# The last unit of a gated graph network handled apart from the loop

**Profiler page.** How to read it: one execution, slowest core, us unless ns; L and a number is a source line. 1 busy time by engine, 2 the same in 40 slices (tenths; PEclk the granted TensorE clock), 3 DMA queues, 4 the chain that set the end, 5 groups by cost and what they waited for, 6 DMA issues and landing times.

```text
span 938.2 us, 11816 instructions
## 1 busy us (share of the span) xinstructions
PE 922.9 (98%) x4049; PEld 760.3 (81%) x4049; DVE 706.2 (75%) x1043; ACT 706.4 (75%) x1387; POOL 29.6 (3%) x40
## 2 busy tenths in 40 slices
PE   8999999999999999999999999999999999999994
PEld 6888888888888888888888888888888888888883
DVE  6776688767886678867787777877778777787757
ACT  5777877787778876788778876877778777877673
POOL 0000010000100001000010000100001000000001
PEclk9999999999999999999999999999999999999997
DMA  6100002100020000300003000030000300000001
GB/s 246 46 23 1 1 8 86 42 1 1 22 92 20 0 0 22 112 0 0 0 22 112 0 0 0 22 112 0 0 0 22 112 0 0 0 22 23 0 0 45
DMA packets 10416, 28.52 MB, mean 30 GB/s; under 512 B 1056, under 2 KB 1056, under 8 KB 10400
## 3 DMA queue, kind: packets, MB, share of 16 engines
q1 hardware_dynamic: 10400, 28.32, 8.2%
HBM read 19.93 MB, written 8.39 MB: 30 GB/s over the span
## 4 chain that ended last, share of the span: by engine, by line
PE 96%; DVE 1%; ACT 1%; DMA 1%; issue 0%; POOL 0%; SPq 0%; DVEq 0%; POOLq 0%
PE ps_agg L266 28%; PE ps_r L262 9%; PE ps_r L261 9%; PE ps_r L260 9%; PE ps_v L261 9%; PE ps_v L260 9%; PE ps_v L262 9%; PE ps_z L261 5%; PE ps_z L260 5%; PE ps_z L262 5%; ACT hn L428 1%; DMA x_all<-in_x 1%; DVE stats L624 0%; DVE x_all L751 0%; DVE ht L588 0%
## 5 line engine op out<-in xcount | busy, mean ns | idle before, releaser
L428 ACT COPY hn<-h_blocks 32x256 f32<-32x256 f32 x752 | 303.4, 403 | 10.7
L417 ACT CAST a_head<-ps_agg 128x512 fp32r<-128x512 f32 x96 | 56.4, 589 | 136.0 <-PE ps_agg L266 136.0
L266 PE MATMUL ps_agg<-adj_head,hn_head 128*128 128x512 f32 x384 | 149.8, 392 | 1.4 <-DVE hn_head L532 1.4
L266 PE MATMUL ps_agg<-adj_rest,hn_head 128*128 128x512 f32 x384 | 149.3, 391 | 0.0
L689 DVE TENSOR_TENSOR rh<-r,ht 128x512 f32<-128x512 f32 x64 | 44.3, 692 | 119.0 <-ACT r L466 119.0
L266 PE MATMUL ps_agg<-adj_head,hn_rest 128*128 128x512 f32 x384 | 102.5, 389 | 0.0
L514 DVE TENSOR_TENSOR a_rest<-ps_agg,a_head 128x512 fp32r<-128x512 f32 x96 | 66.2, 691 | 32.8 <-ACT a_head L417 32.8
L266 PEld LDWEIGHTS ps_agg<-adj_head,hn_head 128*128 128x128 f32 x384 | 72.5, 189 | 17.1 <-DVE hn_head L532 2.1
L266 PEld LDWEIGHTS ps_agg<-adj_rest,hn_head 128*128 128x128 f32 x384 | 72.7, 189 | 15.2
L266 PEld LDWEIGHTS ps_agg<-adj_head,hn_rest 128*128 128x128 f32 x384 | 72.1, 188 | 15.0
L410 ACT ACTIVATE v<-ps_v,bias 128x512 f32<-128x512 f32 x96 | 64.6, 680 | 21.5 <-PE ps_v L262 21.5
(11 more groups left out here) (74 smaller groups left out, 1815.3 us busy)
## 6 DMA issues: line engine op xcount, KB each, us to landing
x_all<-in_x SPq DMA_DIRECT2D x16, 512.0 KB, 5.3
xt<-in_x_t SPq DMA_DIRECT2D x16, 512.0 KB, 4.3
out<-x_all SPq DMA_DIRECT2D x16, 512.0 KB, 2.7
x_all<-in_w_t SPq DMA_DIRECT2D x3, 512.0 KB, 8.1
x_all<-in_adj_t SPq DMA_DIRECT2D x4, 256.0 KB, 6.1
x_all<-in_u_t SPq DMA_DIRECT2D x2, 256.0 KB, 8.0
bias_raw<-in_biases SPq DMA_DIRECT2D x1, 5.0 KB, 6.6
```

The source lines that it names most:

```text
L266: return nc.tensor.matmul(ps_agg[:, k, :], state[:, parity, c, k * P:(k + 1) * P], adjacency[:, c, :], start=c == 0 and state is hn_head a ...
L417: nc.scalar.copy(a_head[:, k, :], ps_agg[:, k, :]).then_inc(a_head_ready, 1)
L428: last = nc.scalar.copy(hn[E * j:E * (j + 1), q, :], h_blocks[E * q:E * (q + 1), j, :])
```

**Timings so far.**

| what | value |
| --- | --- |
| median of 3 runs | 939.32 us |
| span of the profiled execution | 938.2 us |
| TensorE busy (PE) | 922.9 us, 98% of the span |
| VectorE (DVE) busy | 706.2 us, 75% |
| ScalarE (ACT) busy | 706.4 us, 75% |
| GpSimd (POOL) busy | 29.6 us, 3% |
| chain that ended last | TensorE 96% of the span, VectorE 1%, ScalarE 1%, DMA 1% |

**Task.**

```python
# x [16, 512, 256], adj [512, 512]; adjacency used for both in and out
h = x
for _ in range(3):
    a = adj @ h                                  # per graph
    av = concat([a, a], -1)
    z = sigmoid(av @ w3.T + b3 + h @ u3.T + bu3)
    r = sigmoid(av @ w4.T + b4 + h @ u3.T + bu3)
    hv = tanh(av @ w5.T + b5 + (r * h) @ u5.T + bu5)
    h = (1 - z) * h + z * hv
out = layernorm(x + h)                           # over the 256 features, no affine
```

**Patch.** The last pair leaves TensorE's and GpSimd's loops, and unit 47 gets code of its own. In it TensorE does the update gate before the reset gate, and the candidate by halves of 256 nodes, each half in a PSUM tensor of its own. GpSimd forms x + h - z h (`kept`) for the last graph; the last state is then v z + kept, which already holds the residual, formed by halves and blocks of 128 features, transposed by TensorE, and normalised by VectorE straight from PSUM into the output tile, with nodes in their own order (so the host's unpacking of the last graph changes). The last graph's epsilon is added on VectorE, by halves. The other graph of the pair is finished earlier: VectorE does ten of the 16 block copies, ScalarE six, and its statistics, moments and normalisation stand before the last state. The last graph is stored in two halves. The last unit's part of the diff, without semaphores and signatures that follow from it:

```diff
-        ps_turned = [t[:, k, 0:D] for t in (ps_agg, ps_z) for k in range(K)]
+        ps_turned = [t[:, k, 0:D] for t in (ps_r, ps_z) for k in range(K)]
...
+        LAST = UNITS * PAIRS - 1
+        HALVES = 2
+        HN = N // HALVES
+        CH = C // HALVES
+        def half_cols(half):
+            return slice(half * HN, (half + 1) * HN)
+        kept = xt[:, 0, :, :]
...
-            sp.wait_ge(out_stored, 16 * B)
+            store(PAIRS - 2, 0)
+            store(PAIRS - 2, 1)
+            store(PAIRS - 1, 0)
+            for half in range(HALVES):
+                part = slice(half * CH * D, (half + 1) * CH * D)
+                sp.wait_ge(out_ready, B + half)
+                sp.dma_start(out[B - 1, :, part], x_all[:, B - 1, part]).then_inc(out_stored, 16)
+            sp.wait_ge(out_stored, 16 * (B - 1 + HALVES))
...
+            for k in range(K):
+                nc.gpsimd.tensor_tensor(kept[:, k, :], xt[:, 1, k, :], ht[:, 1, k, :], ALU.add).then_inc(last_sum_ready, 1)
+            for k in range(K):
+                pool.wait_ge(z_ready, 2 * LAST + k + 1)
+                nc.gpsimd.tensor_tensor(u3h[:, k, :], z[:, k, :], ht[:, 1, k, :], ALU.mult).then_inc(zh_ready, 1)
+                pool.wait_ge(last_sum_ready, k + 1)
+                pool.wait_ge(zh_ready, k + 1)
+                nc.gpsimd.tensor_tensor(kept[:, k, :], kept[:, k, :], u3h[:, k, :], ALU.subtract).then_inc(kept_ready, 1)
+            inverse_deviation(B - 2, 0)
+            for half in range(HALVES):
+                part = slice(half * CH, (half + 1) * CH)
+                pool.wait_ge(last_eps_added, half + 1)
+                nc.gpsimd.tensor_tensor(rstd[:, 1, part], var_eps[:, 1, part], minus_half[:, part], ALU.pow
+                                        ).then_inc(last_rstd_ready, 1)
         @block.tensor
         def _(pe):
...
-            def weigh(w, acc, head, rest, k, o, first=False, last=False, joins=False):
+            def weigh(w, acc, head, rest, k, o, first=False, last=False, joins=False, nodes=slice(0, N)):
                 cols = slice(o * P, (o + 1) * P)
-                return product(acc[:, o, :], w_head[w][:, k, cols], w_rest[w][:, k, cols],
-                               head[:, k, :], rest[:, k, :], first, last, joins)
-            def unit(i, k_unit):
+                return product(acc[:, o, nodes], w_head[w][:, k, cols], w_rest[w][:, k, cols],
+                               head[:, k, nodes], rest[:, k, nodes], first, last, joins)
+            def update_gate(u, parts):
+                if not (isinstance(u, int) and u == 0):
+                    pe.wait_ge(z_summed, u)
+                for o in range(K):
+                    for k in range(K):
+                        if parts == K and o == 0:
+                            pe.wait_ge(a_head_ready, 2 * u + k + 1)
+                            pe.wait_ge(a_rest_ready, 2 * u + k + 1)
+                        last = weigh("w3", ps_z, a_head, a_rest, k, o, first=k == 0, last=k == K - 1)
+                    if o >= K - parts:
+                        last.then_inc(z_done, 1)
+            def last_candidate(u):
+                for half in range(HALVES):
+                    for o in range(K):
+                        for k in range(K):
+                            weigh("w5", ps_last[half], a_head, a_rest, k, o, first=k == 0, nodes=half_cols(half))
+                for half in range(HALVES):
+                    for k in range(K):
+                        if half == 0:
+                            pe.wait_ge(rh_head_ready, 2 * u + k + 1)
+                            pe.wait_ge(rh_rest_ready, 2 * u + k + 1)
+                        for o in range(K):
+                            last = weigh("u5", ps_last[half], rh_head, rh_rest, k, o, last=k == K - 1,
+                                         nodes=half_cols(half))
+                            if k == K - 1:
+                                last.then_inc(v_done, 1)
+            def unit(i, k_unit, final=False):
                 u = UNITS * i + k_unit
                 parity = k_unit % 2
...
+                if final:
+                    update_gate(u, K)
...
                 else:
                     pe.wait_ge(v_ready, 2 * u)
+                if final:
+                    last_candidate(u)
+                    return
                 for o in range(K):
                     for k in range(K):
                         weigh("w5", ps_v, a_head, a_rest, k, o, first=k == 0)
...
             for k_unit in range(UNITS):
                 unit(0, k_unit)
-            with pe.Fori(1, PAIRS) as i:
+            with pe.Fori(1, PAIRS - 1) as i:
                 for k_unit in range(UNITS):
                     unit(i, k_unit)
+            for k_unit in range(UNITS):
+                unit(PAIRS - 1, k_unit, final=k_unit == UNITS - 1)
             pe.wait_ge(identity_ready, 1)
-            pe.wait_ge(h_ready, 2 * UNITS * PAIRS)
             for c in range(C):
                 for k in range(K):
-                    last = nc.tensor.transpose(ps_turned[c][:, k * P:(k + 1) * P], ht[:, 1, k, c * P:(c + 1) * P],
-                                               identity[:, :])
-                last.then_inc(turned, 1)
+                    if c % CH == 0:
+                        pe.wait_ge(last_y_ready, K * (c // CH) + k + 1)
+                    nc.tensor.transpose(ps_turned[c][:, k * P:(k + 1) * P], v[:, k, c * P:(c + 1) * P],
+                                        identity[:, :]).then_inc(turned, 1)
         @block.scalar
...
+                if last:
+                    moved.then_inc(hn_moved, 1)
+            def gate(u, parts):
+                for o in range(K):
+                    if o < parts:
+                        act.wait_ge(z_summed, u + o + 1)
+                    nc.scalar.activation(z[:, o, :], z[:, o, :], ACT.Sigmoid, bias=bias[:, 0, o:o + 1]
+                                         ).then_inc(z_ready, 1)
             def unit(i, k_unit, last_pair=False):
                 u = UNITS * i + k_unit
...
                     act.wait_ge(u3_done, 2 * u + o + 1)
                     nc.scalar.copy(u3h[:, o, :], ps_r[:, o, :]).then_inc(u3_copied, 1)
-                    if not very_first:
+                    if final:
+                        move(2 + 2 * o, 2, last=o == K - 1)
+                    elif not very_first:
                         move(2 + 3 * o, 3)
+                if final:
+                    gate(u, 2)
                 if very_first:
                     weight_head("w3")
                 for o in range(K):
...
                     unit(i, k_unit)
             for k_unit in range(UNITS):
                 unit(PAIRS - 1, k_unit, last_pair=True)
-            candidate(UNITS * PAIRS)
+            for half in range(HALVES):
+                for o in range(K):
+                    act.wait_ge(v_done, 2 * LAST + K * half + o + 1)
+                    nc.scalar.activation(v[:, o, half_cols(half)], ps_last[half][:, o, half_cols(half)], ACT.Tanh,
+                                         bias=bias[:, 2, o:o + 1]).then_inc(v_ready, 1)
         @block.vector
         def _(dve):
...
             def state(k_unit):
                 return xt[:, k_unit % 2, :, :] if k_unit < 2 else ht[:, k_unit % 2, :, :]
+            def gate_sum(u, o):
+                dve.wait_ge(z_done, u + o + 1)
+                dve.wait_ge(u3_copied, 2 * u + o + 1)
+                nc.vector.tensor_tensor(z[:, o, :], ps_z[:, o, :], u3h[:, o, :], ALU.add).then_inc(z_summed, 1)
+            def reset_state(u, k, h):
+                dve.wait_ge(r_ready, 2 * u + k + 1)
+                nc.vector.tensor_tensor(rh[:, k, :], r[:, k, :], h[:, k, :], ALU.mult).then_inc(rh_ready, 1)
+            def reset_rest(u, k):
+                dve.wait_ge(rh_head_ready, 2 * u + k + 1)
+                rest(rh_rest[:, k, :], rh[:, k, :], rh_head[:, k, :]).then_inc(rh_rest_ready, 1)
+            def finish(u, h):
+                dve.wait_ge(blocks_ready, LAST)
+                for m in range(6, Q * Q):
+                    q, j = m // Q, m % Q
+                    last = nc.vector.tensor_copy(hn[E * j:E * (j + 1), q, :], h_blocks[E * q:E * (q + 1), j, :])
+                last.then_inc(dve_moved, 1)
+                gate_sum(u, 0)
+                residual(u, PAIRS - 1, 0)
+                gate_sum(u, 1)
+                dve.wait_ge(y_ready, B - 1)
+                statistics(PAIRS - 1, 0)
+                reset_state(u, 0, h)
+                dve.wait_ge(stats_ready, B - 1)
+                moments(0)
+                reset_state(u, 1, h)
+                reset_rest(u, 0)
+                reset_rest(u, 1)
+                normalise(PAIRS - 1, 0)
+                for half in range(HALVES):
+                    last_state(half)
+                for half in range(HALVES):
+                    last_moments(half)
+                for half in range(HALVES):
+                    last_normalise(half)
+            def last_state(half):
```

(101 more changed lines are left out.)

**Predicted.** TensorE bounds the kernel nearly throughout, but what follows its last product sets the end. Last product near 924.2, then tanh, update, statistics, power, normalisation and store: 933.8 on a 938.2 span, 4.4 less; forecast 934.9 us, 80% range 932.6 to 937.2.

**After the run.** The edit hardly moved the run time (-0.29%).

The changed kernel takes 936.52 us (median of six runs, 935.87 to 937.37) against 939.39 us (938.64 to 939.55) for the kernel before in the same comparison: a ratio of 0.9971, 95% interval 0.9961 to 0.9981, 2.9 us less.

A forecast was written before the change was run, and what follows sets the result against it.

The forecast's parts named there:

- work which stood in line in the tail: After TensorE's last product: 14.6 us in line, from which subtractions, residual sums and the first graph's finishing would go.
- The step that was mis-sized: GpSimd in the last unit: its four late operations, up to twice VectorE's 0.69 us each, finish before the power becomes urgent.
- The products of half width: TensorE's candidate in the last unit: 48 half-wide products instead of 24 whole ones, about 0.125 us each.
- The strongest way to the other side: Last unit: half-wide products at 0.19 us add 3 us, slow GpSimd operations another 2; about 939.9 us; slower given 0.05.
- The rest of the tail: After the last state: statistics, moments and epsilon 2.1 us, power 1.1, two normalisations about 0.4 each, store 3.0.
- the last power: GpSimd's power for the last graph, after its statistics and before its normalisation: 1.1 us, done at 929.9.
- Finishing the other graph earlier: VectorE's tail: the first graph's statistics, moments and normalisation leave the line; no separate size given.
- The candidate's halves on TensorE: Last unit: 48 half-wide products put the start of the last one near 924.2 us, against 923.60 before.

The follow-up runs named there:

- the fastest kernel: Changed kernel with the reset state in PSUM, GpSimd's power before its last subtraction, and ScalarE normalising the other graph: 934.13 us, ratio 0.9938.

**Why the prediction was right, and where its sum was off.**

**What decided the time.** Forecast were 934.9 us (932.6 to 937.2) and faster; measured were 936.52 us and a ratio of 0.9971, 95% interval 0.9961 to 0.9981: 2.9 us less, where the forecast had summed 4.4. Two distances tell where it came from: the last stretch, from the rest products of the last aggregation to the end of the span, went from 28.9 to 25.9 us, and the tail, from the start of TensorE's last product to the end, from 14.6 to 9.2. The main cause of the gain is that work which stood in line in the tail went elsewhere, which took off 5.4 us. The main cause that it isn't more is a stall of TensorE ahead of the tail: GpSimd's new operations and VectorE's reset operations (r times h, and its rests) kept each other waiting, u5 started 1.84 us late, and the last product came 2.45 us later than before. With GpSimd's late operations left out the ratio is 0.9944; with the reset state kept in PSUM, all work done, 0.9956.

**The step that was mis-sized** is that GpSimd's four late operations (z h and its subtraction, by blocks) cost nothing: "up to twice that leaves GpSimd's four late ones done before the power that the earlier graph needs becomes urgent". Their own length was within the bounds, 1.29 us undisturbed against 0.69 to 1.38. What the sum lacked is the other engine: beside them VectorE's two products with r took 1.17 and 1.49 us in place of 0.69, the two rests 2.35 in place of 1.46, and GpSimd's own grew to 1.75 and 1.53. The forecast put TensorE's last product 0.6 us later than before; counted from the last aggregation's rest products it came at 16.76 us (925.03 - 908.27) against 14.31 before (923.60 - 909.29), 2.45 later. The power for the other graph's normalisation became urgent too, as VectorE waited 0.91 us for it. When the reset state went through PSUM, so that VectorE read one operand from SBUF, these lengths were 0.70, 0.67 and 1.43, and the last stretch fell from 25.9 to 24.5 us. That is the 4.4 us less that the forecast had summed, but the agreement is in part chance: there the last product came 0.4 us later than before and not 0.6, and VectorE waited 1.73 us for the power, which the sum didn't have. That the cause is two SBUF operands, and not ScalarE's order of the gates, is shown by this pair, as the order was the same in both.

**The products of half width** were forecast at about 0.125 us and measured at 0.12. The strongest way to the other side had them at the weight load's 0.19 us, and slow GpSimd operations holding the other graph's normalisation for another 2 us: the first did not come; of the second VectorE's wait of 0.91 us did, and not because GpSimd's operations are slow by themselves.

**The rest of the tail** came out as summed, with small errors both ways: the last power, of half the width, took 0.69 us instead of 1.1, and from the last normalisation's end (931.75) to the end of the span it was 2.45 us instead of 3.0, the last store being 256 KB; the statistics, moments and epsilon took 2.4 us instead of 2.1.

**Finishing the other graph earlier** was a right term, and a large one: with its statistics and moments after the last state and its normalisation before the last one, nothing else moved, the kernel took 939.39 us, ratio 0.9999. **Putting the update gate first** had no term in the sum, and the gain needs it as well: with the reset gate first GpSimd's late operations start 10.8 us after the last aggregation's rest products instead of 7.0, VectorE waits 4.68 us for the power that GpSimd takes up behind them, and the ratio is 0.9996. So the parts don't add up: with the engines' orders as they are, undoing either loses nearly everything. **The candidate's halves on TensorE** had only their price in the sum; what they could give is an earlier first tanh. Without the stall that was worth nothing: with the reset state in PSUM whole products give the same last stretch (24.5 us), because VectorE was at the other graph's normalisation when the tanh was ready. With the stall the halves saved 2.1 us in the profile and 1.2 by the medians; in the profile whole products after the stall fell to a granted clock of 0.50 (1.2 GHz) and halves didn't. **Taking the last pair out of TensorE's loop** alone gives 0.9999.

By the Trainium skill ("SBUF — State Buffer", "Who interferes with whom"), VectorE and GpSimd share one pair of SBUF ports, and an instruction of VectorE with two SBUF inputs keeps out one of GpSimd that reads SBUF, and the other way round, for its whole length, while one with a single SBUF input outside some fast modes doesn't. The traces here agree: 1.17 and 1.49 us with two inputs, 0.70 and 0.67 with one in PSUM, 1.40 for `bn_stats` beside GpSimd and 1.41 without it.

**What stays open.** That the granted clock fell after the stall with whole products was seen in two profiles (stalls of 1.99 and 2.00 us), that it stayed with halves in two others (1.84 and 1.85, the second with the other graph finished late). Whether the width, the slightly longer stall or the moment of the stall decides, no run tells apart. That a normalisation which reads one tensor from SBUF also collided with GpSimd (2.35 and 3.02 us for its four operations instead of 1.38) was measured; whether by its mode or by its two scalars per partition in SBUF wasn't tried. Nor were whole products in the fastest kernel, where the last state starts as soon as the tanh is there and halves may matter again, or the reset gate first with the power ahead of GpSimd's four operations. A fair share for each part of the change can't be given, as undoing two of them singly loses nearly all of it.

**What to carry to other kernels.**

That GpSimd is idle doesn't make work on it free: see what VectorE does in the same microseconds, and put one operand of its urgent two-operand operations into PSUM (here 1.4 us of the last 25.9), or give the work to ScalarE. In a tail, look for everything that could have been done before the last product, and count which queue it stands in; with the collisions gone and ScalarE doing the other graph's normalisation, the kernel took 934.13 us, ratio 0.9938. Compare traces from a common event late in the program when their starts differ by about as much as the effect.

**What the runs showed of the hardware.**

A 128x4 operation of VectorE took 1.26 us when it began 0.06 us after a GpSimd operation of 1.30 us: its length was the rest of the other's. A 128x512 product or sum of two SBUF tensors took GpSimd about 1.29 us and VectorE 0.69 when the other engine didn't disturb it. After stalls of 1.99 and 2.00 us TensorE's whole products ran at 0.43 us and a granted clock of 0.50 from about 1 us after they resumed, in two profiles, while half products after 1.84 and 1.85 us of stall kept 0.12 us and a granted clock of 1.00, in two profiles of two kernels.
